# Layer 1: routing seven steps ahead of the attention, experts beside the last steps

**Profiler page.** How to read it: one execution, slowest core, us unless ns; L and a number is a source line. 1 busy time by engine, 2 the same in 40 slices (tenths; PEclk the granted TensorE clock), 3 DMA queues, 4 the chain that set the end, 5 groups by cost and what they waited for, 6 DMA issues and landing times. The chain is left out here.

```text
span 2363.1 us, 42425 instructions
## 1 busy us (share of the span) xinstructions
PE 1969.3 (83%) x13497; PEld 1138.0 (48%) x13562; DVE 1789.5 (76%) x2995; ACT 1329.3 (56%) x2381; POOL 1303.1 (55%) x1004
## 2 busy tenths in 40 slices
PE   1799999999999999999999999389999999985220
PEld 0456555555555555555555555244555555542120
DVE  3598888988988988988888888276777777767305
ACT  1576676677677677677677675045555555552000
POOL 0486776776876776776777776222223222212650
PEclk9799999999999999999999999589999999997555
DMA  7523532532542541541541550533333333310117
GB/s 185 131 72 70 126 82 65 128 87 58 130 100 51 128 105 41 126 109 37 126 113 38 116 125 6 149 98 97 100 100 99 104 107 98 100 62 3 29 39 216
DMA packets 196935, 221.69 MB, mean 94 GB/s; under 512 B 28856, under 2 KB 139488, under 8 KB 192672
## 3 DMA queue, kind: packets, MB, share of 16 engines
q1 hardware_dynamic: 194720, 215.49, 35.5%
q0 software_dynamic: 2048, 4.16, 0.6%
HBM read 165.40 MB, written 54.24 MB: 93 GB/s over the span
## 5 line engine op out<-in xcount | busy, mean ns | idle before, releaser
L685 POOL TENSOR_TENSOR dBx<-REP,BC 128x1024 f32<-128x1024 f32 x256 | 603.1, 2359 | 288.4 <-DVE dA L845 245.8
L845 DVE TENSOR_TENSOR_SCAN dA<-dA,dBx 128x512 f32<-128x512 f32 x512 | 626.4, 1224 | 113.9 <-ACT dA L555 63.0
L374 PE MATMUL UP<-xnT,W 128*128 128x512 f32 x1024 | 517.7, 625 | 52.5 <-ACT hT L564 40.4
L383 PEld LDWEIGHTS DN<-W,hT 128*128 128x128 f32 x4096 | 469.4, 192 | 110.0 <-issue 99.7
L383 PE MATMUL DN<-W,hT 128*128 128x128 f32 x4096 | 496.1, 278 | 0.3 <-ACT GD L571 0.3
L564 ACT ACTIVATE hT<-UP,b 128x512 f32<-128x512 f32 x512 | 355.2, 694 | 88.5 <-PE UP L374 84.5
L555 ACT ACTIVATE dA<-REP,A 128x512 f32<-128x512 f32 x512 | 354.1, 695 | 69.9 <-DVE PR L854 69.6
L854 DVE TENSOR_TENSOR PR<-dA,BC 128x512 f32<-128x512 f32 x512 | 353.3, 690 | 31.5 <-DVE dA L845 18.8
L1528 DVE TENSOR_REDUCE NM<-S 128x4 f32<-128x1024 f32 (+1 forms) x192 | 234.9, 1223 | 129.1 <-PE S L1218 106.1
L374 PEld LDWEIGHTS UP<-xnT,W 128*128 128x128 f32 x1024 | 180.5, 195 | 280.0 <-issue 145.7
L1379 ACT ACTIVATE PT<-S 128x1024 f32<-128x1024 f32 x192 | 197.0, 1026 | 140.6 <-PE S L1232 108.3
(11 more groups left out here) (242 smaller groups left out, 2858.0 us busy)
## 6 DMA issues: line engine op xcount, KB each, us to landing
REP<-s_delta SPq DMA_DIRECT2D x128, 256.0 KB, 7.8
REP<-s_dx SPq DMA_DIRECT2D x128, 256.0 KB, 7.2
BC<-s_b SPq DMA_DIRECT2D x128, 256.0 KB, 8.3
s_parts<-SPL SPq DMA_DIRECT2D x32, 384.0 KB, 2.8
s_dx<-tz SPq DMA_DIRECT2D x16, 512.0 KB, 3.2
WE<-in_L_ffn_we SPq DMA_DIRECT2D x32, 256.0 KB, 3.0
s_y<-zeros SPq DMA_DIRECT2D x32, 256.0 KB, 3.1
YC<-s_y SPq DMA_DIRECT2D x16, 512.0 KB, 6.0
```

The lines of the kernel that those rows point to most:

```text
L374: nc.tensor.matmul(UP[k % 2][:], W1[:, e % E0, f * P:(f + 1) * P], xnT[:, q, :], start=True, stop=True).then_inc(upf.sem, 1)
L383: last = nc.tensor.matmul(DN[:, j * P:(j + 1) * P], hT[:, e % 2, f, j * P:(j + 1) * P], W2[:, e, f, :], start=(f == 0), stop=(f == FB - 1))
L685: nc.gpsimd.tensor_tensor(dBx[:, s % 2], DX[:, h, j:j + 2, :], BC[:, q // 2, q % 2, :].unsqueeze(1).to_broadcast([P, 2, T0]), ALU.mult).th ...
L845: nc.vector.tensor_tensor_scan(h, h, dBx[:, k // 2 % 2, k % 2, :], 0.0, ALU.mult, ALU.add).then_inc(scan_done.sem, 1)
```

**Timings so far.**

| what | value |
|---|---|
| time, median of 3 (lowest to highest) | 2349.91 us (2349.65 to 2363.62) |
| the profiled execution, its span | 2364.9 us, 2363.1 us |
| mean granted clock of TensorE in it | 0.923 |
| busy: PE, DVE, ACT, POOL | 1969.3, 1789.5, 1329.3, 1303.1 us |
| layer 1, first normalisation and first scores | at 1500.0 and 1532.5 us |
| last addition of the attention to X, start of the experts' block | just before 2159.6 us |
| experts' block: slot map; gather, products, scatter; combination | 2159.6 to 2210.3; to 2308.2; to 2363.1 us |
| POOL, mean of one: sum, first and second remainder of the rotary split | 1267, 1158, 1426 ns |
| DMA YC<-s_y, 512 KB, issue to landing | 6.0 us |

**Task.**

```python
x = L0_attn_x                                   # (32, 256, 128)
xn = _layernorm(x, axis=-1)
x = x + _L0_attn_ref(xn, ...) + _L0_ffn_ref(xn, ...)      # layer 0: scan block and experts
xn = _layernorm(x, axis=-1)
x = x + _L1_attn_ref(xn, ...) + _L1_ffn_ref(xn, L1_ffn_wg, L1_ffn_we)

def _L1_attn_ref(x, ...):        # 16 heads of 8, rotary part of 4, causal softmax, y @ Wc, per sequence of 256
    ...
def _L1_ffn_ref(x, wg, we):      # E = 128 experts, C = 32 places each, T = 8192 tokens
    logits = xt @ wg
    gates = jax.nn.softmax(logits, axis=-1)
    e1 = jnp.argmax(gates, axis=-1)
    mask1 = jax.nn.one_hot(e1, E, dtype=logits.dtype)
    e2 = jnp.argmax(jnp.where(mask1 > 0, -jnp.inf, logits), axis=-1)
    mask2 = jax.nn.one_hot(e2, E, dtype=logits.dtype)
    ...                          # g1, g2: the two gates over their sum
    loc1 = (running count of e1 in mask1) - 1
    loc2 = (running count of e2 in mask2) + counts1[e2] - 1
    v1, v2 = loc1 < C, loc2 < C
    buf = zeros(E * C, d); buf[e1 * C + loc1] += xt * v1; buf[e2 * C + loc2] += xt * v2
    yb = jnp.einsum('ecd,edf->ecf', buf.reshape(E, C, d), we).reshape(E * C, d)
    return (g1 * v1)[:, None] * yb[idx1] + (g2 * v2)[:, None] * yb[idx2]
```

**Modification.** Routing and attention of a sequence are taken apart. Normalisation, transposition, router logits, top two, counts and places of sequence n + 7 stand in the step of the attention of sequence n; the transposed input is kept in a ring of 11 for the later q, k and v. Each step also makes one-hot codes of the places within an expert, multiplies them with the token numbers, and adds a small product of four matmuls to a map with one row per expert (first and second choices apart). After the last routing, the map of second choices is moved right by the count of first choices of its expert, in six conditional moves by powers of two, and is put into the order of the slots by twelve small matmuls. Gather, transposes, products and scatter of eight batches of 16 experts then stand beside the last seven steps of the attention, one batch every ten half-units. The gate difference travels as a 129th column with the token, and the results are weighed before the scatter, so that the combination is two plain additions for each group of eight tiles; its eight groups stand at the half-units of FINAL. Expert weights are no longer kept whole but loaded by batch into two buffers. The loop is gone; all steps are written out. The statistics stand ahead of the memsets. The block experts1 is deleted.

```diff
@@ -975,6 +975,12 @@
 LEAD = 4
 UNITS = 6
 HS1 = 2 * UNITS
+AHEAD = 7
+RING = AHEAD + BUF + 1
+NG, NV, BATCHES = E1 * CAP // P, 2, 8
+YBUF, WBUF = 4, 2
+FAR = float(1 << 15)
...
-    PE_AT = dict(xnt=-22, qk=-20, rot=-18, vg=-4, count=(0, 2), total=6, p1=0, nmt=12, p2=17, pv=(21, 23, 27, 30), ot=(32, 34), yt=37, wc=41)
-    ACT_AT = dict(xT=-21, v=-3, spl=(-15, -12), cs=(2, 5), nm=13, exp=18, osb=(26, 32), yT=39)
-    DVE_AT = dict(t1=-18, t2=-16, top=-1, mk=1, loc=(3, 7), mx=1, nms=12, epi=(34, 37), x=42, offsets=(7, 10, 13, 16, 19, 22, 27, 31))
-    POOL_AT = dict(norm=-24, qk=-18, r1=-16, spl=-9, keep=0)
-    SP_AT = dict(xn=-23, parts=-9, load=-7, nm=14, nm_in=15)
+    R = -HS1 * AHEAD
+    PE_AT = dict(xnt=-22, g=-16, count=(-13, -10), map=-3, qk=-20, rot=-18, v=-3, p1=0, nmt=12, p2=17, pv=(21, 23, 27, 30), ot=(32, 34), yt=37, wc=41)
+    ACT_AT = dict(xT=-21, cs=(-10, -7), v=-1, spl=(-15, -12), nm=14, exp=18, osb=(26, 32), yT=39)
+    DVE_AT = dict(top=-15, mk=-13, loc=(-9, -6), oh=-4, add=-2, t1=-18, t2=-15, mx=1, nms=12, epi=(34, 37), x=42)
+    POOL_AT = dict(norm=-23, keep=-13, val=-4, qk=-16, r1=-13, spl=-11)
+    SP_AT = dict(xn=-11, parts=-8, load=-7, nm=14, nm_in=16)
+    MAPPED = HS1 * (NSEQ - 1) + R
+    GATHER = MAPPED + 8
+    EVERY = 10
+    FINAL = (376, 378, 381, 384, 389, 392, 395, 398)
...
-        with eng.Fori(0, (NSEQ - 2 - BUF) // BUF) as i:
-            for k in range(BUF):
-                step(i * BUF + (BUF + k), k)
-        for c in range(NSEQ - 2, NSEQ + 3):
-            step(c, c % BUF)
...
+        for now in range(R - 24, HS1 * (NSEQ + 3)):
+            def due(at):
+                if (now - at) % HS1 == 0 and 0 <= (now - at) // HS1 < NSEQ:
+                    n = (now - at) // HS1
+                    yield n, n % BUF
+
+            half(due, now)
...
+    def batch(at, now):
+
+        if (now - GATHER - at) % EVERY == 0 and 0 <= (now - GATHER - at) // EVERY < BATCHES:
+            yield (now - GATHER - at) // EVERY
...
-                sp.dma_start(WE[:, bass.ds(n * (E1 // NSEQ), E1 // NSEQ), :],
...
+        def half(due, now):
+            for n, m in due(R + SP_AT["xn"]):
+                sp.wait_ge(kept.sem, kept.at(n, 1))
+                sp.dma_start(xn_d.rearrange("(i p) d -> p i d", p=P)[:, n * J1:n * J1 + J1, :], XN[:, m]).then_inc(xn_stored[m], 16)
+                sp.dma_start(y_d.rearrange("(p c r) d -> p c (r d)", p=P, c=NSEQ)[:, n:n + 1, :], zeros[:].unsqueeze(1)).then_inc(yzero, 16)
+            for k in range(4):
+                for b in range(WBUF):
+                    if now == MAPPED - 16 + 8 * b + 2 * k:
+                        weights(b, k)
+                for b in batch(9 + 2 * k, now):
+                    if b + WBUF < BATCHES:
+                        weights(b + WBUF, k)
...
+            for g in range(8):
+                if now == FINAL[g]:
+                    if g == 0:
+                        for i in range(YBUF):
+                            sp.wait_ge(scattered[i], 16 * NG // YBUF)
+                    if g >= 2:
+                        sp.wait_ge(added, g - 1)
+                    for c in range(2):
+                        sp.dma_start(YC[:, g % 2, c, :, :], yv[:, c, 8 * g:8 * g + 8, :]).then_inc(y_loaded[g % 2], 16)
+                if g < 7 and now == FINAL[g] + 9:
+                    sp.wait_ge(added, g + 1)
+                    sp.dma_start(ov[:, 8 * g:8 * g + 8, :], X[:, 8 * g:8 * g + 8, :]).then_inc(stored, 16)
...
+        sp.wait_ge(added, 8)
...
+        sp.wait_ge(x_upd.sem, x_upd.at(NSEQ - 1, 1))
+        sp.dma_start(ov[:, 62:64, :], X[:, 62:64, :]).then_inc(stored, 16)
+        sp.wait_ge(stored, 16 * 9)
...
-            for n, m in due(PE_AT["xnt"]):
+            for n, m in due(R + PE_AT["xnt"]):
                 pe.wait_ge(xn_ready.sem, xn_ready.at(n, 2))
-                if known(n):
-                    pe.wait_ge(rope.sem, rope.at(n - 1, 2))
-                    pe.wait_ge(top.sem, top.at(n - 2, 4))
-                pe.wait_ge(nm_copied.sem, nm_copied.at(n - 3, 1))
...
+                if n >= AHEAD + 2:
+                    pe.wait_ge(v_done.sem, v_done.at(n - AHEAD - 2, 1))
+                if n >= AHEAD + 3:
+                    pe.wait_ge(nm_copied.sem, nm_copied.at(n - AHEAD - 3, 1))
...
+                pe.wait_ge(xT_done.sem, xT_done.at(min(n + AHEAD, NSEQ - 1), 1))
+                if n >= BUF:
+                    pe.wait_ge(nm_copied.sem, nm_copied.at(n - BUF, 1))
...
+            for n, m in due(R + PE_AT["g"]):
+                pe.wait_ge(xT_done.sem, xT_done.at(n, 1))
+                if n >= AHEAD:
+                    pe.wait_ge(rope.sem, rope.at(n - AHEAD, 2))
+                for j in range(J1):
+                    last = nc.tensor.matmul(FR[:, j * P:(j + 1) * P], xnT[:, n % RING, j * P:(j + 1) * P], wvg[:, P:], start=True, stop=True)
+                last.then_inc(fr_g.sem, 1)
+            for n, m in due(PE_AT["v"]):
+                if n + AHEAD + 1 < NSEQ:
+                    pe.wait_ge(top.sem, top.at(n + AHEAD + 1, 4))
+                pe.wait_ge(rope.sem, rope.at(min(n + 1, NSEQ - 1), 2))
+                if n >= 2:
                     pe.wait_ge(nm_copied.sem, nm_copied.at(n - 2, 1))
-                else:
-                    pe.wait_ge(rope.sem, rope.at(n + 1, 2))
...
-                last.then_inc(fr_vg.sem, 1)
+                    last = nc.tensor.matmul(FR[:, j * P:(j + 1) * P], xnT[:, n % RING, j * P:(j + 1) * P], wvg[:, 0:P], start=True, stop=True)
...
-                for n, m in due(PE_AT["count"][j]):
+                for n, m in due(R + PE_AT["count"][j]):
...
+            for n, m in due(R + PE_AT["map"]):
+                pe.wait_ge(told.sem, told.at(n, 1))
+                pe.wait_ge(carried.sem, carried.at(n, J1))
+                for c in range(2):
+                    for j in range(J1):
+                        last = nc.tensor.matmul(ACC[:, c * NV * CAP:(c + 1) * NV * CAP], MK[:, j, c, :], OV[:, 2 * j + c].rearrange("p v s -> p (v s)"),
+                                                start=(j == 0), stop=(j == J1 - 1))
+                last.then_inc(mapped.sem, 1)
+            if now == MAPPED:
+                pe.wait_ge(route.sem, route.at(NSEQ - 1, 8))
+                nc.tensor.matmul(ACC[:, 0:2], CS[:, 0:P], ident[:, P - 2:P], start=True, stop=True).then_inc(totals, 1)
+            if now == MAPPED + 6:
+                pe.wait_ge(decoded, DECODED)
+                for j in range(4):
+                    for x in range(3):
+                        last = nc.tensor.matmul(ACC[32 * j:32 * j + 32, x * NG:(x + 1) * NG], dec[:, x, :], ident[:].rearrange("p (g j) -> p g j", j=4)[:, :, j],
+                                                start=True, stop=True, tile_position=(0, 32 * j))
+                last.then_inc(placed, 1)
+            for b in batch(5, now):
+                pe.wait_ge(gathered[b % 2], 64 * (b // 2 + 1))
+                pe.wait_ge(decoded, DECODED + 1)
+                if b:
+                    pe.wait_ge(yb_done, b)
+                for k in range(4):
+                    last = nc.tensor.transpose(ACC[:, k * P:(k + 1) * P], XG[:, b % 2, k, 0:D], ident[:])
+                last.then_inc(grouped, 1)
+            for b in batch(7, now):
+                pe.wait_ge(tr_copied, b + 1)
+                pe.wait_ge(we_loaded[b % WBUF], 64 * (b // WBUF + 1))
+                for k in range(4):
+                    for j in range(4):
+                        last = nc.tensor.matmul(ACC[32 * j:32 * j + 32, k * P:(k + 1) * P], XGT[:, k, 32 * j:32 * j + 32], WE[:, b % WBUF, 4 * k + j, :],
+                                                start=True, stop=True, tile_position=(0, 32 * j))
+                last.then_inc(applied, 1)
...
+        def half(due, now):
+            for n, m in due(R + ACT_AT["xT"]):
                 act.wait_ge(fr_x.sem, fr_x.at(n, 1))
...
+                if n >= RING:
+                    act.wait_ge(fr_v.sem, fr_v.at(n - RING, 1))
+                nc.scalar.copy(xnT[:, n % RING, :], FR[:, 0:L]).then_inc(xT_done.sem, 1)
...
+            for b in batch(6, now):
+                act.wait_ge(grouped, b + 1)
+                if b:
+                    act.wait_ge(applied, b)
+                nc.scalar.copy(XGT[:].rearrange("p k q -> p (k q)"), ACC[:]).then_inc(tr_copied, 1)
+                act.wait_ge(weighed, 3 * b + 1)
+                nc.scalar.activation(wsl[:, b % 2], wsl[:, b % 2], ACT.Exp).then_inc(wexp, 1)
+            for b in batch(9, now):
+                act.wait_ge(applied, b + 1)
+                act.wait_ge(weighed, 3 * b + 3)
+                if b >= YBUF:
+                    act.wait_ge(scattered[b % YBUF], 64 * (b // YBUF))
+                for k in range(4):
+                    last = nc.scalar.activation(YB[:, b % YBUF, k, :], ACC[:, k * P:(k + 1) * P], ACT.Copy, scale=wsl[:, b % 2, k:k + 1])
+                last.then_inc(yb_done, 1)
...
+            for n, m in due(R + POOL_AT["keep"]):
```

(152 more changed lines are left out.)

316 lines of the change are left out of this document (60 added, 256 removed).

**Forecast.** TensorE paces the steady steps; the experts' block, bound by DMA, runs alone behind them. 2349.9 - 203 + 60 - 8 + 8 + 20 + 25 = 2252, plus 8 for unseen couplings: 2260 us, range 2215 to 2305.

**Effect.** Run time went down by 3.6%.

The changed kernel takes 2268.18 us (median of 4, 2265.14 to 2271.21) against 2350.14 us (median of 4): 82 us less. The ratio, taken over the single runs, is 0.9635, with a 95% interval of 0.9603 to 0.9667; the ratio of the two medians is 0.9651.

The account below looks back on a forecast made before the run.

Parts of the forecast that it names:

- the serial stage of 203 us: Experts' block alone behind the last attention step, 2159.6 to 2363.1 us at half clock; the change removes all 203 us.
- couplings that no row showed: Whole kernel: 8 us added to the summed 2252 us for couplings not seen.
- the lead-in: Before the first scores: seven steps of routing alone, 8 to 9 us each, add 60 us; earlier statistics give back 8.
- the steady steps: Attention steps with routing: four small map matmuls and split v/gate product, less loop overhead, add 0.3 us in 25 steps, 8 us.
- the last ten steps: Forecast as the last seven steps, which carry the experts: nearly full GpSimd and TensorE's waits for gathers add 20 us.
- the tail: After the attention: combination starts at the last scatter, moves 12.6 MB in 45 us, half hidden, adding 25 us.
- the statistics ahead of the memsets: Start of the kernel: statistics moved ahead of the memsets give back perhaps 8 us.
- GpSimd nearly full with its indirect DMAs: Last seven steps: 64 indirect DMAs of 1.0 us plus gaps, eight per 15.6 us, beside 4 us of rotary sums.
- TensorE waiting in order for the gathers: Last seven steps: TensorE waits in order for gathers from the nearly full GpSimd; 20 us for these steps.
- the routing that has ended paying for the products on TensorE: Last seven steps: their routing work is gone, which pays for the experts' products on TensorE; no separate size given.

**Why the prediction was right, and where it missed.**

**The time.** Forecast 2260 us, in a range of 2215 to 2305; measured 2268.18 against 2350.14. The forecast took the serial stage of 203 us away, gave 105 back in four parts, and added 8 for couplings that no row showed. By the spans the same parts gave back 103.7 us: 51.9 for the lead-in instead of 52, -3.2 for the steady steps instead of 8, 36.6 for the last ten steps instead of 20, and 18.4 for the tail instead of 25. So one part was right, and the other three missed by -11, +17 and -7 us and cancelled: that the sum came so close is in part luck.

**The main cause.** A step is the attention of one sequence, and the copies of its score maxima mark the steps below. Gather, products, scatter and combination of the experts ran alone behind the attention at a granted clock of 0.50, bound by GpSimd's issue of indirect DMAs and by chains between engines; now they run beside attention steps that they lengthen little. With the experts put back behind the attention, and all else of the change kept, the kernel took 2338.5 us: this overlap is worth 70 of the 82 us. The trace shows both sides of it: 105 us less behind the last maxima (42.4 instead of 147.7), against 34 us more in the last ten steps, which took 226.5 instead of 192.9 us. The other part (map summed per step, weighing before the scatter, two plain additions, against routing ahead) nets only 12 us; its pieces were not separated.

**Seven steps of routing ahead: right.** Forecast 60 us of lead-in, less 8 for the statistics ahead of the memsets. First normalisation to first scores grew from 32.5 to 89.1 us, 56.6, and the first normalisation came 6.7 us sooner. Each sequence took 7.74 us, a little under the estimated 8 to 9: two rounds of count, copy and pick in series. It is the largest price of the change.

**The steady steps: wrong in sign.** Forecast 0.3 us more per step, 8 us in all; the 21 steps after the first maxima took 392.5 us against 395.7. The work was there: TensorE was busy 376.4 instead of 368.8 us. But before, TensorE also waited for q and k at the first scores of a step, 24.4 us in this stretch. PE's wait in the kernel before from 1550 to 1946 us, then in the kernel after from 1602 to 1994 us (total, times, longest; PEld is the weight load in front of the same matmul):

```profile
PE S L1206 <- DMA QS<-s_parts: 24.4, 21, 3.0
```

```profile
PEld S L1252 <- DMA QS<-s_parts: 8.9, 21, 0.9
PE S L1252 <- DMA QS<-s_parts: 3.3, 7, 0.6
```

The wait fell by 21.1 us. The added work took 7.6 us of that, and new short waits of TensorE, for the maxima (6.0 us) and for the top two (4.0 us), took 10.0 more. The step that failed is that added busy time simply adds to the pace: a wait in the same step can shrink. Where little wait is left, added work counts nearly in full in the commonest step: eight further small matmuls, 0.23 us busy a step, lengthened it from 18.54 to 18.78 us, and the mean of 19 steps by 0.13. What made q and k earlier (the second remainder of the rotary split two half-units earlier in GpSimd's order, 256 KB of weights a step less, the loop gone) was not separated.

**The last ten steps: too small, and by another path.** Forecast 20 us, on three grounds: GpSimd nearly full with its indirect DMAs, TensorE waiting in order for the gathers, and the routing that has ended paying for the products on TensorE. Measured 36.6 us against the kernel before, 33.6 against the kernel with the experts behind the attention. None of the three held as put. GpSimd was busy 95 of 227 us, or some 114 with the gaps of 0.3 us behind its 64 DMAs. TensorE waited 2.8 us for gathers, and VectorE 8.1. And the products were not paid for: TensorE was busy 189.7 us in these steps, against 174.0 before and 169.4 with the experts behind the attention. The products took 12.0 us of it and the transposes of the gathered tokens 6.5; the six costliest groups of the attention took 117.3 instead of 112.6 us, beside a granted clock of 0.88 instead of 0.93.

The indirect DMAs are the largest single cause all the same: without them the ten steps took 207.5 us, 19.0 less. TensorE's waits from 1994 to 2199 us, and then its wait for q and k in the last ten steps with the experts behind the attention:

```profile
PE S L1252 <- DMA QS<-s_parts: 19.0, 8, 3.4
...
PE ACC L1389 <- DMA XG<-s_xn,idx: 2.8, 2, 2.2
```

```profile
PE S L1252 <- DMA QS<-s_parts: 18.8, 8, 3.7
```

The wait for q and k is as long with the experts as without. What grew is the chain that brings q and k, and TensorE's added work lies beside it: with the products left out TensorE waited 25.1 us for q and k instead of 19.0, and the ten steps shortened by only 4.8. GpSimd's part of that chain, from the rotary sum to the end of the second remainder, took 64.8 us over the last six sequences, 50.7 without the indirect DMAs, and 48.4 with the experts behind the attention. The last of the six, the longest (14.6 us; the others took 7.6 to 13.9), in the chain of waits (start, us, what; SPq is SyncE's issue of the loads):

```profile
2164.46 0.05 POOL t L1519
...
2171.16 1.02 POOL s_y L1553
...
2176.05 1.17 POOL t L1522
...
2177.95 1.16 POOL SPL L1525
...
2179.13 3.60 DMA s_parts<-SPL
...
2182.80 0.72 SPq L1181
...
2189.91 7.54 DMA QS<-s_parts
...
2197.50 0.61 PE S L1252 x2
```

The rotary sum (L1519) starts at 2164.5 and takes 1.27 us; its first remainder (L1522) starts at 2176.1: eight indirect DMAs, 1.3 us apart, stand between them in GpSimd's order. That GpSimd keeps a fixed order agrees with the Trainium skill, "PSUM — Partial Sum Buffer", section "Engine vs sequencer instructions": the queues of ScalarE, VectorE and GpSimd are strictly first in, first out. Then follow the store, twelve loads issued in 7.5 us, and 7.5 us until they land.

Of the 19.0 us, 6.5 fall in the very last step, where TensorE's wait for the last maxima shrank from 6.5 to 1.6 us. This wait comes from the combination: VectorE takes its first addition of y in order ahead of the last scores' maximum, so it waited 4.8 us for a load that could only be issued at 2210.4, behind the last scatter. Timeline of the kernel after:

```profile
2210.38 8.96 SPq L1224 DMA_DIRECT2D YC<-s_y  x6
...
2215.84 1.23 DVE L1713 TENSOR_TENSOR X<-YC,X 128x1024 f32<-128x1024 f32 x1 [4.82 <-DMA YC<-s_y]
2217.10 1.23 DVE L1715 TENSOR_TENSOR X<-YC,X 128x1024 f32<-128x1024 f32 x1
2218.24 1.22 DVE L1705 TENSOR_REDUCE NM<-S 128x4 f32<-128x1024 f32 x1
...
2220.41 0.39 PE L1319 MATMUL FR<-identb,NMS 128*128 128x128 bf16 x2 [6.54 <-DVE NMS L1623]
```

The last step took 22.2 us, 15.6 without the indirect DMAs and 14.7 with the experts behind the attention. Two terms that the forecast left out or set to zero add to it: without the 24 later weight loads the ten steps took 7.9 us less, without the products 4.8. The gains of the three runs sum to 31.7 of the 33.6 us by which the experts lengthen these steps, but each is a single run, and as a wait can take the place of what is left out, they need not add.

**The tail: 25 forecast, 18.4 measured, and not as a stage behind the attention.** The combination stretches the attention's own end, and the 6.5 us by which it held up the last maxima are not in the 18.4. The last maxima are copied at 2220.8 us, but their store stands in SyncE's queue behind two loads and a store of the combination (issued at 2225.2, and 4.7 us to land), so the second pass of the last sequence begins at 2232.5, 11.6 us after the copy, against 4.8 us before. Near the end VectorE adds in order, first when a load of y has landed. Timeline of the kernel after:

```profile
2245.38 0.71 PE L1420 MATMUL EP<-wc,yT 128*128 128x128 f32 x4
...
2250.13 1.22 DVE L1715 TENSOR_TENSOR X<-YC,X 128x1024 f32<-128x1024 f32 x1
2251.27 0.42 DVE L1697 TENSOR_TENSOR X<-EP,X 128x256 f32<-128x256 f32 x1
2251.83 1.09 PE L1410 MATMUL EP<-ident,OSB 128*128 128x128 f32 x4 [4.95 <-DVE X L1697]
```

The attention's product was ready at 2246.1 and its addition ran at 2251.3, so the transposes of the last sequence waited 4.95 us. This is read from the trace; no run changed the tail's order.

**What to carry to other kernels.**

A serial stage in which engines wait for each other can be worth spreading over a stage that is bound elsewhere: here it took 82 us off a stage of 203, 70 of them by the overlap. Price three things first: the lead that the spread part needs (7.7 us for each sequence routed ahead), the chain that its instructions cut in two on an engine with free time (GpSimd was busy 95 of 227 us in the last ten steps, yet at worst eight issues stood inside a chain that TensorE waited for), and the orders that put the last item of the old work behind the new transfers (6.5 us before the last maxima, on VectorE). Work added to the busiest engine can cost less than its busy time where the step already holds waits. And a wait that is as long as before does not clear what it waits for: here its length stayed at 19 us while the step grew.

**What was unexpected of the hardware.**

With GpSimd memsets of 1380 elements (1.25 us each, four in a row) in place of the indirect DMAs (1.0 us and a gap of 0.3 us each), a few small VectorE instructions beside them took very long: one cast of 32 elements took 4.70 us and three scalar operations on 4 elements 2.12, 3.73 and 5.90 us, where the medians of the same instructions in the changed kernel are 0.18 and 0.16 us. Each of these four ended within 0.05 us of the last memset of its row. Timeline of that run:

```profile
2113.61 1.17 POOL L1529 TENSOR_TENSOR t<-t,SPL 128x512 f32<-128x512 f32 x1 [1.51 <-ACT SPL L1472]
2113.65 5.90 DVE L1679 TENSOR_SCALAR wsl<-wsl 128x4 f32<-128x4 f32 x1
2114.71 4.82 POOL L1506 MEMSET busy<- 128x1380 f32 x4
```

The Trainium skill, "SBUF — State Buffer", section "Summary: rules for kernel authors", states that when VectorE is in a two-port mode, or has two inputs in SBUF while the GpSimd operation reads SBUF, the second of the two to issue is blocked until the first finishes. The trace agrees that VectorE's instruction was held, but it was held past the first GpSimd instruction and through the four memsets behind it, 5.90 us in all; no row shows VectorE's mode, and no run separated this from other causes.

An indirect DMA occupied GpSimd for 1.0 us whether it gathered or scattered. The last scatter began on GpSimd at 2208.06 us and landed 2.24 us later, 1.26 us after GpSimd was through with it, which agrees with the Trainium skill, "Perfetto Trace Analysis", section "DMA Instruction — SWDGE (GPSIMD)": the profiled interval ends when the descriptors are written, not when the data has moved.
